# Tying each gather of a graph attention layer to a signal of VectorE

### Which function is being tuned?

```python
K_h, V_h, Q_h = x @ Wk + bk, x @ Wv + bv, x @ Wq + bq      # per node, 96 wide
E = edge_attr @ We + be                                    # per edge, 96 wide
score = K_h[src] * Q_h[dst] / sqrt(12) * E
score = exp(clip(score.sum(-1, keepdims=True), -5, 5))     # per edge and head
wV = segment_sum(V_h[src] * score, dst)
Z = segment_sum(score, dst)
out = layernorm(x + wV / (Z + 1e-6))
```

### Which lines change?

In the loop over the groups, the second, third and fourth gather of a group each wait for one more signal of VectorE: that of the node sums 18 groups behind the one that is gathered, of the feature product 12 groups behind, and of the key product 14 groups behind. The first gather of a group keeps its wait for the messages 16 groups behind. Ahead of the loop, the early gather number n (from 0) waits for the matmuls of table pair n - 3 (pairs counted from 1), with at most pair 25.

```diff
 QE_RING = 3
+TABLES_BEHIND = 3
+LEAD = 13
...
             def gather_early(groups):
                 for group in groups:
                     for t in range(GROUP_TILES):
+                        made = min(group * GROUP_TILES + t - TABLES_BEHIND, TABLE_TILES // 2)
+                        if made > 0:
+                            pool.wait_ge(t_mm, made)
                         room_for(group * GROUP_TILES + t)
                         gather(kv[:, group, t, 0:DIM], x_rows, group, t, landing_of(group, t))
+
+            def keep_pace(round_, t):
+
+                if t == 1 and round_ >= ADDED:
+                    pool.wait_ge(e_acc, round_ - ADDED + 1)
+                if t == 2 and round_ + 1 >= 0:
+                    pool.wait_ge(e_qe, round_ + 2)
+                if t == 3 and round_ + 1 >= TURNED:
+                    pool.wait_ge(e_kq, round_ + 1 - TURNED + 1)
...
                     for t in range(gathered_tiles(group)):
+                        keep_pace(group - LEAD, t)
                         room_for(gathered_before(group) + t)
                         gather(kv[:, slot, t, :], kv_table, group, t, landing_of(group, t))
```

### Where does the old version spend its time?

One profiled execution on the slowest core, in us unless ns is written; L12 is line 12 of the kernel. 1 busy time (PEld: TensorE's weight loads), 2 busy tenths in 40 slices (PEclk: granted clock), 3 DMA queues, 4 the chain that ended last, 5 costly groups with the idle time before them and its releaser, 6 DMA issues.

```text
span 940.5 us, 24473 instructions
## 1 busy us (share of the span) xinstructions
PE 727.2 (77%) x3571; PEld 434.2 (46%) x3571; DVE 785.0 (83%) x4620; ACT 721.1 (77%) x4040; POOL 698.2 (74%) x744
## 2 busy tenths in 40 slices
PE   5868888888887778768787787778677778787764
PEld 4654555455554444435444444444444444444433
DVE  4419999999998978888888879789897988898865
ACT  3458999999997777768876887878777787878732
POOL 6777777777777777777777777777777777777772
PEclk9989999999999898989987999999989897979895
DMA  9988656656665555545555665655656565556432
GB/s 214 329 196 226 171 163 164 167 163 167 164 163 144 146 165 149 149 135 163 156 144 135 163 160 146 156 145 156 155 152 155 137 172 143 156 152 170 115 86 53
DMA packets 122304, 149.23 MB, mean 159 GB/s; under 512 B 57071, under 2 KB 90623, under 8 KB 122132
## 3 DMA queue, kind: packets, MB, share of 16 engines
q0 software_dynamic: 34736, 70.56, 29.4%
q1 hardware_dynamic: 87088, 76.15, 29.1%
q10 hardware_dynamic: 310, 0.87, 0.3%
HBM read 137.51 MB, written 9.98 MB: 157 GB/s over the span
## 4 chain that ended last, share of the span: by engine, by line
POOL 35%; issue 24%; DVE 20%; DMA 13%; DVEq 6%; SPq 1%; ACT 0%; POOLq 0%; PE 0%
POOL kv L585 35%; DMA kv<-kv_table,src_idx 10%; DVE early_t L1016 6%; DVE qe_t L866 3%; DVEq L422 3%; DVEq L1006 2%; DVE node_stage L858 2%; DVE kq L883 2%; DVE node_stage L904 2%; DMA q_table<-node_stage 2%; DVE ps_last L890 1%; DVE clipped L897 1%; DMA span_dram<-row_span 1%; DVE acc_t L923 1%; DMA w_all<-biases_in 1%
## 5 line engine op out<-in xcount | busy, mean ns | idle before, releaser
L585 POOL DMA_INDIRECT kv<-kv_table,src_idx x700 | 662.2, 946 | 213.3 <-issue 198.3
L685 ACT COPY early_t<-x_t 97x1 f32 x2944 | 290.8, 190 | 0.2 <-issue 0.2
L1179 PE MATMUL ps_eq<-ea,w_all 128*96 128x512 f32 (+1 forms) x262 | 151.1, 661 | 57.4 <-DVE qe_t L866 55.4
L1016 DVE COPY early_t<-x_t 97x1 f32 x2944 | 193.5, 140 | 0.1
L714 ACT ACTIVATE ps_last<-clipped 128x32 f32<-128x32 f32 x196 | 39.2, 200 | 164.2 <-DVE clipped L897 161.3
L1186 PE MATMUL ps_eq<-pick_t,q_win 128*96 128x512 f32 (+1 forms) x262 | 148.1, 650 | 11.2 <-ACT e_t L709 6.2
L695 ACT ACTIVATE distance<-rel_bc,neg_part 80x512 bf16<-80x512 bf16 x196 | 138.3, 706 | 0.8 <-issue 0.8
L890 DVE TENSOR_REDUCE ps_last<-kq 128x32 f32<-128x384 f32 x196 | 108.1, 551 | 28.9 <-issue 27.2
L1222 PE MATMUL ps_qe_seg<-node_stage 128*104 128x80 f32 x784 | 94.5, 267 | 43.9 <-DVE acc_t L923 29.3
L703 ACT ACTIVATE pick_t<-distance 80x512 f32<-80x512 bf16 x196 | 123.2, 629 | 6.2
L1222 PE MATMUL ps_last<-node_stage 128*104 128x80 f32 x780 | 93.2, 265 | 34.9 <-DVE acc_t L923 24.7
(11 more groups left out here) (97 smaller groups left out, 846.6 us busy)
## 6 DMA issues: line engine op xcount, KB each, us to landing
ea<-ea_t_in SPq DMA_DIRECT2D x196, 192.0 KB
rel_bc<-rel_rows_dram SPq DMA_DIRECT2D x196, 80.0 KB
kv<-kv_table,src_idx POOLq DMA_INDIRECT x700
q_win<-q_table SPq DMA_DIRECT2D x196, 30.0 KB
kv_table<-node_stage SPq DMA_DIRECT2D x5, 576.0 KB, 5.6
x_t<-x_t_in SPq DMA_DIRECT2D x5, 480.0 KB, 14.6
node_stage<-x_rows_in SPq DMA_DIRECT2D x11, 192.0 KB, 3.8
out<-node_stage SPq DMA_DIRECT2D x11, 192.0 KB
```

Of the source, the lines that this page charges most:

```text
L585: pool.indirect_dma_start(rows[0:n, :], None, table, bass.IndirectOffsetOnAxis(ap=src_idx[0:n, tile:tile + 1], axis=0)).then_inc(semaphore ...
L685: last = nc.scalar.copy(staged(local, row), column)
L1016: last = nc.vector.tensor_copy(staged(local, row), column)
L1179: nc.tensor.matmul(ps_eq[2 * group % 3][0:DIM, 0:n], w_e, ea[:, slot, 0:n], start=True, stop=True).then_inc(e_e, 1)
```

### How long did it take before?

| | us |
|---|---|
| median of 3 runs | 943.54 |
| lowest and highest | 942.44, 944.1 |
| the profiled execution, its own time | 942.39 |
| its span | 940.5 |
| busy: VectorE (DVE) | 785.0 (83%) |
| busy: TensorE (PE) | 727.2 (77%) |
| busy: ScalarE (ACT) | 721.1 (77%) |
| busy: GpSimd (POOL) | 698.2 (74%) |

### What was predicted before the run?

The prediction took GpSimd's gathers, one every 1.25 us, to bound the kernel. To 943.5 us it added 2.6 us for the early gathers and 0.2 us for the loop, giving 946.3 us, range 943.9 to 949.5.

### Did it help?

The kernel needs nearly the same time, 0.41% more.

| | before | after |
|---|---|---|
| median, us | 943.54 (8 runs, 942.42 to 944.24) | 947.05 (8 runs, 946.11 to 948.66) |
| the profiled execution, its own time | 942.39 | 944.81 |
| its span | 940.5 | 942.9 |
| busy: GpSimd | 698.2 | 698.4 |
| busy: VectorE | 785.0 | 786.0 |

The medians differ by 3.5 us. The ratio is 1.0041, with a 95% interval of 1.003 to 1.0052, which is 2.8 to 4.9 us more.

A forecast was written before the change was run, and what follows sets the result against it.

The forecast's parts named there:

- slower was its likeliest outcome: Whole kernel: chance 0.68 of slower, against 0.25 for within 0.2% and 0.07 for faster.
- GpSimd sets the time: Whole kernel: 736 gathers at a pitch of 1.25 us fill 4.8 to 925.7 us; unrecovered holds reach the end whole.
- The early hold of 2.6 us: Before the loop: the seventh gather, started at 12.79 us, must wait for the third table pair, ending at 15.41 us.
- The 0 to 0.7 us for the first wait in the loop: Group 12's third gather waits for the first feature product, adding 0 to 0.7 us if both move with the early gathers.
- all later waits in the loop would be found satisfied: Loop after group 12: VectorE's rounds of about 3.5 us beat a group's gathers at some 4.7 us, so nothing is held.
- a satisfied extra wait is free: GpSimd's gathers: 24 already behind two waits pay the same 0.30 us, so a satisfied extra wait is priced at nothing.
- The risk named for this: GpSimd's added waits: if satisfied ones cost 0.01 us each, some 560 would add 5.6 us.
- The way to no slowdown: Kernel start: fewer gathers in flight bring loads and first table pairs about 2 us sooner; hold some 0.5 us, time 944.0 us.

### Why was the prediction right?

The prediction was 946.3 us, in a range of 943.9 to 949.5, and slower was its likeliest outcome; the kernel took 947.05.

**The main cause.** The kernel went from 943.54 to 947.05 us because the early gathers now wait for the first table pairs, which come later than the gathers would, and because GpSimd, which from there to 16 us before the end starts a gather every 1.25 us, has no slack in which to make this up. In the profiled execution the fifth and the sixth gather were held by 2.6 us. With the early waits alone the kernel took 947.44 us against 943.08; with the loop's waits alone it took 943.21. With the early waits made three pairs looser it took 943.42, and two pairs stricter 949.03. So what counts is when the early waits are satisfied. The number of waits does not: the loop has nearly all of them.

**That GpSimd sets the time** (0.95 us for a gather and 0.30 us of gap, 736 times) was right. In all six traces the end comes 15.6 to 16.0 us after the start of the last gather, whether that started at 924.81 or at 932.97 us. From the 37th gather on, the mean pitch is 1.25 us in every stretch of every trace. The busy shares don't show this: GpSimd's is 74% before and after, the lowest of the four engines in the table, and VectorE's 83%. The gap is part of the pitch and isn't counted as busy. The Trainium skill says in Perfetto Trace Analysis, section What "DMA-bound" means, that a kernel can be bound by the sequencer that issues its DMAs, whose track is then solid with DMA slices that are descriptor generation and not data movement. This trace agrees that the issuing engine can be the limit, with the DMA engines busy for only 0.57 of the time from 250 to 850 us; it differs in the sign, for GpSimd's track is not solid but 76% busy there (453.76 of 600 us).

**The early hold of 2.6 us** was right as a mechanism. The prediction took the end of the third pair in the trace of before, 15.41 us, less the start of the seventh gather, 12.79. In the trace of after, 2.04 us fell on the fifth gather and 0.58 us on the sixth, 2.6 in all. That the two agree to a tenth is partly luck. There the third pair ended at 14.25 us and held nothing; the first two pairs did it, and each gather began only 0.26 to 0.28 us after the end of its pair (the profile models the ends of matmuls), a step that the prediction left out. Nor is the last gather, 2.5 us later, the hold alone: beside the 2.6 us one early gather took 0.85 us more than the usual 0.94, against which GpSimd began 0.29 us sooner and three early gathers of the kernel before had taken 0.56 us more than usual. As a term of the sum the hold was a little small, for the medians differ by 3.5 us. It came from one trace and one start of the first pair. That start waits, by the profile, for the load of the biases and was anywhere from 9.21 to 11.07 us in six traces. In the kernel before no gather waited for it; now it goes into the time of the fifth gather us for us: with the early waits alone the pair began 1.64 us later than in the trace after and that gather 1.65 us later. By the program those two kernels do the same up to there, so this is taken as scatter. That the timed runs had a late start more often than the profiled one is argued from this and not shown, since they leave no trace.

**The 0 to 0.7 us for the first wait in the loop**, that of the third gather of group 12 for VectorE's first feature product, was not needed. The prediction took both to move alike; the product moved by 1.3 us and the gather by 2.6, so the product ended 0.5 us ahead of it. That all later waits in the loop would be found satisfied was right: 943.21 us with them alone, ratio 1.0002 (0.9993 to 1.0011).

**That a satisfied extra wait is free** was read from 24 gathers that already had two waits, and was right. The trace shows why. The semaphore instructions of GpSimd's sequencer went from 181 to 706, with a median of 17 ns. First the kernel before, one line of the program (count; least, median and longest ns; first and last start):

```profile
L592 POOLq EVENT_SEMAPHORE  x181: 17/17/2991, 46.2 to 915.9; - x181
```

The kernel after:

```profile
L594 POOLq EVENT_SEMAPHORE  x706: 17/17/114, 15.3 to 919.9; - x177
```

That is 525 x 0.017 = 9 us of sequencer time, and none of it reached the end: the gap between gathers stayed at 0.30 us. The sequencer waits ahead of the gathers, as its longest wait in the kernel before shows. It took 2.99 us from 46.2 us on, and two gathers started during it, each with the ordinary gap before it; so had the next two, at 49.25 and 50.50 us:

```profile
L592 POOLq EVENT_SEMAPHORE  x1: 2991/2991/2991, 46.2 to 46.2; - x1
46.75 0.94 POOL L585 DMA_INDIRECT kv<-x_rows_in,src_idx  x1 [0.30 <-issue]
48.00 0.94 POOL L585 DMA_INDIRECT kv<-x_rows_in,src_idx  x1 [0.30 <-issue]
```

By this record even a wait that is not yet satisfied when the sequencer comes to it is free, if its signal comes before the gather's turn. The risk named for this, 5.6 us at 0.01 us for each of some 560 waits, did not come; by the program there are 529.

**The way to no slowdown**, loads and first pairs about 2 us sooner with fewer gathers in flight, was not seen either. The first pair began at 9.92 us before and at 9.21, 10.85 and 11.07 us in the three kernels that held their early gathers: no gain that can be told from the scatter.

### What carries over to other kernels?

Before tying an engine to a signal, ask whether it runs at a constant pitch to the end: take the starts of its instructions in several stretches and not its busy share. If it does, as here, a wait whose signal comes before its turn costs nothing (497 such waits in the loop did not move the time), and one whose signal comes later, even in the first 15 us, is paid in full at the end. Where a wait hangs on something at the very start, its price scatters with the loads there, so leave a margin of a few signals (six pairs behind cost nothing here, three cost 3.5 to 4.4 us) or leave it out.

### What did the runs show of the hardware?

The first table pairs took TensorE about twice as long as later ones though the granted clock reads 1.00 (2.4 GHz) throughout: in the kernel before their starts are 2.06 and 1.92 us apart, and 0.97 from the fourth pair on. By stretch (length in us, busy, matmuls, clock, DMA share, GB/s):

```profile
11.00:13.00 2.00, 2.00 (x6) 1.00 1.06 244
13.00:15.00 2.00, 2.00 (x6) 1.00 1.01 226
15.00:17.00 2.00, 2.00 (x10) 1.00 1.05 244
```

These are the same matmuls, 6 in 2 us and then 10. In the kernel after two pairs ran at the slow pace, and with the early waits alone three. No run here tells why; it made the hold longer, since the gathers waited for just these pairs.

The share of the chain of waits that falls to GpSimd fell from 35% to 8%, though its pitch is the same and the end still follows its last gather. First the trace of before, then that of after:

```profile
POOL 35%; issue 24%; DVE 20%; DMA 13%; DVEq 6%; SPq 1%; ACT 0%; POOLq 0%; PE 0%
...
DVE 31%; DMA 25%; issue 22%; DVEq 10%; POOL 8%; PE 2%; SPq 1%; ACT 0%; POOLq 0%
```

It is 14% with the loop's waits alone and 34 to 39% in the four kernels without them. So it fell with the waits that name VectorE as the last to release a gather, though such a gather has the ordinary gap and was not held; that the chain is followed from GpSimd to VectorE there is argued, not shown. Such a share is no measure of who sets the pace.

One early gather took 1.68 to 2.02 us in place of 0.94 in five of the six traces (1.79 us at 27.29 us in the kernel after); in that of the kernel before the longest at that stage took 1.04. What lengthens it is open. It adds 0.7 to 1.1 us to one profiled execution over another.
